# Rotation's pair swap by DMA and its cosine on VectorE, normalisation applied by ScalarE, a plain maximum for unmasked blocks

## What was changed

Three things change, and with them the tick lists. The unit's reduction keeps its masked form for blocks on the diagonal and becomes a plain `tensor_reduce` for the others (4 of 12 units of a head, all 128x512). Both layer normalisations are applied by ScalarE as `x * rstd + (-mean * rstd)`, with two more small operations on GpSimd for the shift. In the rotation, two DMAs write the pairs swapped (odd partitions from even ones and the reverse) in place of VectorE's shuffle, and VectorE multiplies by the cosine in place of GpSimd.

```diff
-COS, SIN, ROT, PART0, REM, PART1, PART2 = 1, 1, 3, 4, 5, 6, 7
+SWAP, SIN, ROT, PART0, REM, PART1, PART2 = 1, 2, 3, 4, 5, 6, 7
...
-UNITS_F = {(1, 0): 3, (4, 0): 0, (1, 1): 2, (2, 0): 2, (3, 0): 0}
+UNITS_F = {(1, 0): 3, (4, 0): 0, (1, 1): 1, (2, 0): 1, (3, 0): 2}
-UNITS_L = [5, 5, 5, 7, 1, 3, 4, 1, 0, 8, 1, 2, 6, 0, 0, 1, 7, 6, 6, 2]
-UNITS_T = [7, 3, 3, 6, 5, 4, 0, 0, 7, 4, 2, 7, 2, 0, 3, 6, 2, 8, 5, 2]
+UNITS_L = [2, 3, 4, 6, 1, 4, 5, 1, 1, 6, 1, 6, 8, 0, 2, 2, 7, 6, 5, 2]
+UNITS_T = [7, 2, 3, 8, 0, 4, 0, 0, 9, 0, 1, 7, 1, 2, 4, 4, 8, 5, 5, 4]
...
-X_LOAD, STATS, AGGR, RSTD, APPLY = 20, 24, 28, 29, 31
+STATS, AGGR, RSTD, APPLY = 20, 24, 25, 27
-LN2_RSTD, LN2_APPLY = {7: 0, 14: 1}, {8: 0, 9: 2, 15: 4, 16: 6}
+LN2_RSTD, LN2_APPLY = {10: 0, 14: 1}, {11: 0, 12: 2, 15: 4, 16: 6}
...
+            def swap_pairs(b, u):                     # SyncE, one tick after the projection
+                n = 8 * b + u
+                sp.wait_ge(prep_ev, prep_at(b, "rope", u))
+                if n > 0:
+                    sp.wait_ge(rp_rot, n)
+                for odd in range(2):
+                    sp.dma_start(swp[odd:P:2, :], raw[1 - odd:P:2, n % 3, :]).then_inc(rp_swp, 16)
...
+            def apply(count, n, src, t, rs_ready, out_ready):      # ScalarE
+                act.wait_ge(rs_ready, 4 * count)
+                a.activation(xn[:, t], src[:, t], ACT.Identity, bias=shift_n[:, n, t:t + 1],
+                             scale=rstd[:, n, t:t + 1]).then_inc(out_ready, 1)
...
             def rotate(b, t):                         # VectorE
...
-                    v.stream_shuffle(swp[:], raw[:, (8 * b + u) % 3], [d ^ 1 for d in range(32)]).then_inc(v_ord, 1)
-                    dve.wait_ge(v_ord, 2 * (8 * b + u) + 1)
-                    v.tensor_tensor(swp[:], swp[:], sin_s[:, c * CW:(c + 1) * CW], ALU.mult)\
+                    v.tensor_tensor(rot[:, u % 2], raw[:, (8 * b + u) % 3], cos_s[:, c * CW:(c + 1) * CW], ALU.mult)\
                         .then_inc(v_ord, 1)
+                    dve.wait_ge(rp_swp, 32 * (8 * b + u + 1))
+                    v.tensor_tensor(swp[:], swp[:], sin_s[:, c * CW:(c + 1) * CW], ALU.mult).then_inc(v_ord, 1)
...
-                v.tensor_tensor_reduce(out=bank, in0=bank, in1=mask[:, off:off + w], scale=1.0,
-                                       scalar=NEG, op0=ALU.add, op1=ALU.max,
-                                       accum_out=mx[:, g % 2, j, u:u + 1]).then_inc(a_free, 1)
+                if i // 4 == c:
+                    v.tensor_tensor_reduce(out=bank, in0=bank, in1=mask[:, off:off + w], scale=1.0,
+                                           scalar=NEG, op0=ALU.add, op1=ALU.max,
+                                           accum_out=mx[:, g % 2, j, u:u + 1]).then_inc(a_free, 1)
+                else:
+                    v.tensor_reduce(out=mx[:, g % 2, j, u:u + 1], in_=bank, axis=AX.X, op=ALU.max)\
+                        .then_inc(a_free, 1)
```

More of the change, by code:

```diff
@@ L57 @@
 PAST, NOW, NEXT, LATER = -1, 0, 1, 2
[L60 to L63, removed]
+BANK7 = {0: ("rope", NEXT, 0), 1: ("v", NEXT, 0), 3: ("rope", NEXT, 1), 5: ("wo", PAST, 0), 6: ("rope", NEXT, 2),
+         7: ("turn", NOW, 1), 8: ("wo", PAST, 1), 9: ("rope", NEXT, 3), 10: ("v", NEXT, 1), 11: ("wo", PAST, 2),
+         12: ("wo", PAST, 3), 13: ("v", NEXT, 2), 14: ("ln2", PAST, 0), 15: ("ln2", PAST, 1), 16: ("v", NEXT, 3),
+         18: ("ln2", PAST, 2), 19: ("ln2", PAST, 3),
          20: ("turn", NOW, 3), 21: ("y", PAST, 0), 22: ("y", PAST, 1), 23: ("rope", NEXT, 4), 24: ("y", PAST, 2),
@@ L149 @@
 PARTS = [(0, slice(0, T), (0, 1), dict(load=25, recip=28, store=29, spread=30, norm=35)),
-         (1, slice(0, CW), (2, 3), dict(load=36, recip=39, store=40, spread=41, norm=43)),
+         (1, slice(0, CW), (2, 3), dict(load=36, recip=39, store=40, spread=41, norm=44)),
          (1, slice(CW, T), (4,), dict(load=43, recip=46, store=47, spread=48, norm=50))]
@@ L221, in program @@
         rstd = sb("rstd", [P, 2, TB])
+        shift_n = sb("shift_n", [P, 2, TB])
         raw = sb("raw", [P, 3, CW])
@@ L268, in program @@
         prep_ev = sem("prep_ev")
-        rp_cos = sem("rp_cos")
+        rp_swp = sem("rp_swp")
         rp_rem = sem("rp_rem")
@@ L420, in tick @@
                         heads(b + whose, t - NX * whose)
+                u = rope_unit(t, SWAP)
+                if u is not None and live(b + NEXT):
+                    swap_pairs(b + NEXT, u)
                 turned = turn_before(b, t)
@@ L429, in tick @@
                         load_stack(b + whose, g, (2 * (t - first), 2 * (t - first) + 1))
-                if t == X_LOAD and live(b + LATER):
-                    load_x(b + LATER)
                 if t == OUT_STORE and live(b + PAST):
@@ L440, in network @@
                     store_heads(b, F_AT - 0.5)
+                if live(b + LATER):
+                    load_x(b + LATER)
             frames(tick, network)
@@ L467, in std @@
                 g.tensor_scalar(r, mv[:, n, blocks, 1], EPS, None, ALU.add).then_inc(rs_ready, 1)
-                pool.wait_ge(rs_ready, 2 * count + 1)
+                pool.wait_ge(rs_ready, 4 * count + 1)
                 g.tensor_tensor(r, r, power[:, blocks], ALU.pow).then_inc(rs_ready, 1)
+                pool.wait_ge(rs_ready, 4 * count + 2)
+                g.tensor_tensor(shift_n[:, n, blocks], mv[:, n, blocks, 0], r, ALU.mult).then_inc(rs_ready, 1)
+                pool.wait_ge(rs_ready, 4 * count + 3)
+                g.tensor_scalar(shift_n[:, n, blocks], shift_n[:, n, blocks], -1.0, None, ALU.mult)\
+                    .then_inc(rs_ready, 1)
             def rope(b, t):
@@ L481, in rope @@
                         .then_inc(rp_rem, 1)
[L482 to L489, removed]
             def split_shift(b, gr):
@@ L585, in split, with norms @@
                     a.activation(parts[:, u % 2, 1], raw[:, (8 * b + u) % 3], ACT.Copy).then_inc(rp_p1, 1)
+            def apply(count, n, src, t, rs_ready, out_ready):
+                act.wait_ge(rs_ready, 4 * count)
+                a.activation(xn[:, t], src[:, t], ACT.Identity, bias=shift_n[:, n, t:t + 1],
+                             scale=rstd[:, n, t:t + 1]).then_inc(out_ready, 1)
+            def norms(b, t):
+                if live(b + PAST) and t in LN2_APPLY:
+                    n, f = LN2_APPLY[t], b + PAST
+                    for q in (n, n + 1):
+                        apply(2 * f + n // 4 + 1, 1, res, q, n2_rs, n2)
+                if live(b + LATER) and APPLY <= t < APPLY + TB:
+                    apply(b + LATER + 1, 0, xn, t - APPLY, n1_rs, n1)
             def copy_out(b, step):
@@ L619, in tick @@
                     exponential(b, t, 1)
+                norms(b, t)
+                if live(b):
                     exponential(b, t, 2)
@@ L686, in aggregate @@
                 ins.then_inc(mv_ready, 1)
[L688 to L692, removed]
             def rotate(b, t):
@@ L697, in rotate @@
                     c = rope_tile(u)[2]
-                    if 8 * b + u > 0:
-                        dve.wait_ge(rp_rot, 8 * b + u)
                     dve.wait_ge(prep_ev, prep_at(b, "rope", u))
-                    v.stream_shuffle(swp[:], raw[:, (8 * b + u) % 3], [d ^ 1 for d in range(32)]).then_inc(v_ord, 1)
-                    dve.wait_ge(v_ord, 2 * (8 * b + u) + 1)
-                    v.tensor_tensor(swp[:], swp[:], sin_s[:, c * CW:(c + 1) * CW], ALU.mult)\
+                    if 8 * b + u >= 2:
+                        dve.wait_ge(rp_rem, 8 * b + u - 1)
+                    v.tensor_tensor(rot[:, u % 2], raw[:, (8 * b + u) % 3], cos_s[:, c * CW:(c + 1) * CW], ALU.mult)\
                         .then_inc(v_ord, 1)
+                    dve.wait_ge(rp_swp, 32 * (8 * b + u + 1))
+                    v.tensor_tensor(swp[:], swp[:], sin_s[:, c * CW:(c + 1) * CW], ALU.mult).then_inc(v_ord, 1)
             def rotated(b, t):
@@ L709, in rotated @@
                     dve.wait_ge(v_ord, 2 * (8 * b + u) + 2)
-                    dve.wait_ge(rp_cos, 8 * b + u + 1)
                     v.tensor_tensor(rot[:, u % 2], rot[:, u % 2], swp[:], ALU.add).then_inc(rp_rot, 1)
@@ L721, in max_unit @@
                 i, c, w = UNITS[u]
-                off = CW + P - w if i // 4 == c else 0
+                off = CW + P - w
                 dve.wait_ge(a_mm, n + 1)
                 bank = ps[:, n % 3, 0:w]
-                v.tensor_tensor_reduce(out=bank, in0=bank, in1=mask[:, off:off + w], scale=1.0,
-                                       scalar=NEG, op0=ALU.add, op1=ALU.max,
-                                       accum_out=mx[:, g % 2, j, u:u + 1]).then_inc(a_free, 1)
+                if i // 4 == c:
[5 more added lines that the diff above has]
+                        .then_inc(a_free, 1)
                 if n % AG == AG - 1:
@@ L761, in norms @@
             def norms(b, t):
[L762 to L765, removed]
                 f = b + LATER
@@ L773, in norms @@
```

(3 more changed lines are left out.)

## What the kernel has to compute

```python
def layernorm(x):                                   # no weights
    return (x - mean(x)) / sqrt(var(x) + 1e-5)
def rope(x, cos, sin):
    x1, x2 = x[..., ::2], x[..., 1::2]
    return x * cos + stack([-x2, x1], -1).reshape(x.shape) * sin
def attn(x):                                        # (8, 1024, 256)
    q, k, v = split(x @ Wqkv)                       # 16 heads of 16
    q, k = rope(q), rope(k)
    att = softmax(where(causal, q @ k.T * 16 ** -0.5, -inf))
    return (att @ v) @ Wo + bo
def ffn(x):
    gf = global_net(x.mean(1)); out = x
    for _ in range(3):
        tf = coupling_net(out)                      # 256 -> 256 -> 128 -> 64 -> 1, gelu
        out = out + (0.1 + r * (0.7 * gf + 0.3 * tf - 0.5) * 2) * twist(out)
    return out
x = x + attn(layernorm(x)); x = x + ffn(layernorm(x))
```

## Where the time went without the edit

| what | before |
|---|---|
| time, median of 3 runs (lowest to highest) | 1868.62 us (1867.41 to 1868.94) |
| the profiled execution: time, span | 1860.76 us, 1859.0 us |
| PE (TensorE matmul) busy, instructions | 1574.3 us (85%), 8384 |
| DVE (VectorE) busy, instructions | 1335.4 us (72%), 4116 |
| ACT (ScalarE) busy, instructions | 1034.4 us (56%), 2039 |
| POOL (GpSimd) busy, instructions | 580.9 us (31%), 830 |
| mean granted TensorE clock, share of full speed | 0.943 |
| 760 to 980 us, busy of 220 us: PE, DVE, ACT, POOL | 196.72, 175.47, 131.90, 76.31 us |
| L488 POOL rot<-raw,cos_s, x64 | 85.6 us, 1337 ns each |
| L703 DVE swp<-swp,sin_s 128x512, x64 | 51.5 us, 805 ns each |
| L656 ACT with a bias, 128x256 from PSUM, x48 | 22.7 us, 473 ns each |
| VectorE's wait for L488 POOL, before L711 | 4.0 us, 2 times |
| stack loads KS<- and QS<-, 128 KB each, issue to landing | 6.8 and 7.3 us |
| DMA QS<-shp in the chain of waits near 766 us | 2.67 us |
| DMA engines' mean busy share, 760 to 980 us | 0.41 |

### Its profile

One profiled execution on the slowest core, in us unless ns is written; L12 is line 12 of the kernel. 1 busy time (PEld: TensorE's weight loads), 2 busy tenths in 40 slices (PEclk: granted clock), 3 DMA queues, 4 the chain that ended last, 5 costly groups with the idle time before them and its releaser, 6 DMA issues.

```text
span 1859.0 us, 26289 instructions
## 1 busy us (share of the span) xinstructions
PE 1574.3 (85%) x8384; PEld 666.5 (36%) x8384; DVE 1335.4 (72%) x4116; ACT 1034.4 (56%) x2039; POOL 580.9 (31%) x830
## 2 busy tenths in 40 slices
PE   3479888898889888998889988998898988798866
PEld 1124324443234333443334333443334432243232
DVE  3488698777887788877877688877887677576123
ACT  1126656555656466655656466565766466465723
POOL 3534253401643035411544026410534016110300
PEclk9669989999999999999999999999999999899978
DMA  2715725342364135451363234551363222600300
GB/s 87 121 47 86 128 68 93 77 79 31 112 110 92 26 82 108 90 89 24 119 102 79 46 71 104 98 98 21 108 102 83 35 59 93 92 24 1 104 14 23
DMA packets 103035, 140.61 MB, mean 76 GB/s; under 512 B 14192, under 2 KB 66544, under 8 KB 102896
## 3 DMA queue, kind: packets, MB, share of 16 engines
q1 hardware_dynamic: 102896, 138.92, 37.4%
HBM read 87.23 MB, written 50.86 MB: 74 GB/s over the span
## 4 chain that ended last, share of the span: by engine, by line
PE 46%; DVE 24%; DMA 10%; ACT 9%; POOL 4%; issue 4%; SPq 2%; POOLq 0%; ACTq 0%; DVEq 0%
PE ps L836 45%; DVE ps L725 10%; DMA recip_dram<-den 4%; ACT prob L602 3%; DMA rec<-recip_dram 2%; DMA QS<-q_parts_dram 2%; ACT raw L664 2%; DVE rec L814 2%; DVE oT L819 1%; DVE rec L815 1%; DVE oT L817 1%; DVE mx L725 1%; ACT raw L659 1%; DVE stats L680 1%; DMA QS<-shp 1%
## 5 line engine op out<-in xcount | busy, mean ns | idle before, releaser
L725 DVE CUSTOM_DVE_ANT_0 ps<-ps,mask 128x512 f32<-128x512 f32 (+3 forms) x1536 | 821.1, 582 | 312.0 <-PE ps L836 308.4
L602 ACT ACTIVATE prob<-ps 128x512 f32<-128x512 f32 (+1 forms) x1280 | 644.6, 559 | 241.5 <-PE ps L836 237.2
L836 PE MATMUL ps<-KS,QS 96*128 96x512 bf16 (+3 forms) x1536 | 469.4, 345 | 119.0 <-DVE mx L725 92.8
L508 POOL TENSOR_SCALAR_AFFINE_SELECT prob<-prob 128x256 f32<-128x256 f32 (+1 forms) x384 | 193.2, 506 | 991.4 <-ACT prob L602 991.0
L836 PE MATMUL ps<-QS,KS 99*128 99x512 bf16 (+3 forms) x1536 | 437.3, 339 | 68.0 <-ACT prob L602 37.8
L836 PE MATMUL ps<-prob,V 128*32 128x512 f32 (+3 forms) x3072 | 325.1, 511 | 31.6 <-ACT osb L594 20.5
L836 PEld LDWEIGHTS ps<-KS,QS 96*128 96x128 bf16 x1536 | 144.8, 100 | 511.9 <-DVE mx L725 315.8
L836 PEld LDWEIGHTS ps<-QS,KS 99*128 99x128 bf16 x1536 | 143.9, 100 | 256.1 <-ACT prob L602 144.2
L725 DVE DVE_READ_ACCUMULATOR2_ANT mx<- 128x1 f32 x1536 | 215.8, 140 | 0.2
L836 PE MATMUL ps<-oT,w_s 128*128 128x512 f32 x384 | 190.5, 619 | 0.0
L836 PE MATMUL ps<-prob,w_s 64*128 64x256 f32 (+2 forms) x576 | 158.1, 475 | 8.5 <-ACT prob L656 4.6
(11 more groups left out here) (83 smaller groups left out, 1421.9 us busy)
## 6 DMA issues: line engine op xcount, KB each, us to landing
KS<-k_parts_dram SPq DMA_DIRECT2D x192, 128.0 KB, 6.8
QS<-q_parts_dram SPq DMA_DIRECT2D x192, 128.0 KB, 7.3
q_parts_dram<-parts SPq DMA_DIRECT2D x32, 384.0 KB, 3.2
k_parts_dram<-parts SPq DMA_DIRECT2D x32, 384.0 KB, 2.9
heads_dram<-osb SPq DMA_DIRECT2D x24, 512.0 KB, 3.5
xn<-in_x SPq DMA_DIRECT2D x8, 1024.0 KB, 8.5
res<-in_x SPq DMA_DIRECT2D x8, 1024.0 KB, 6.9
out_y<-res SPq DMA_DIRECT2D x8, 1024.0 KB, 7.4
```

The lines of the kernel that those rows point to most:

```text
L508: g.affine_select(out=block_in, in_=block_in, compare_op=ALU.is_ge, fill=0.0, base=0, pattern=[[0, 2], [0, n], [1, P]], channel_multiplier ...
L602: a.activation(prob[:, buffer(b, step, pair), h % 2, 0:w], ps[:, s_bank(n), 0:w], ACT.Exp, scale=float(D) ** -0.5).then_inc(s_free, 1)
L725: v.tensor_tensor_reduce(out=bank, in0=bank, in1=mask[:, off:off + w], scale=1.0, scalar=NEG, op0=ALU.add, op1=ALU.max, accum_out=mx[:, g ...
L836: return t_.matmul(dst, lhsT, rhs, start=first, stop=last)
```

## On the chip

The edit cost 3.6% of the run time.

| what | after | before, same chip |
|---|---|---|
| time, median (lowest to highest) | 1933.5 us (1928.56 to 1936.77) | 1868.01 us (1865.85 to 1868.94) |
| ratio, 95% interval | 1.036, 1.0333 to 1.0386 | |
| the profiled execution: time, span | 1928.56, 1926.6 us | 1860.76, 1859.0 us |
| PE, DVE, ACT, POOL busy | 1600.3, 1234.4, 1093.4, 528.5 us | 1574.3, 1335.4, 1034.4, 580.9 us |
| mean granted TensorE clock | 0.930 | 0.943 |

What follows compares the result with a forecast made beforehand. TensorE was taken to bound most of the frame, with VectorE close behind. About 15 us off the chain's units plus 35 us of TensorE's waits, less 8 us for ScalarE, gave 42 us less: 1827 us, between 1790 and 1857 us.

Steps and rivals of the forecast that it cites:

- nearly neutral on VectorE: Rotation on VectorE: the shuffle's 48.3 us go, 64 cosine products at about 805 ns bring 52 us.
- The counter-case: Rotation: VectorE stands at swaps queued behind stack loads, costing TensorE 1 us per piece, about 1885 us; chance of slower 0.08.
- The gain of 42 us from less work on VectorE: Whole kernel: about 15 us off the chain's units, 35 us off TensorE's waits, 8 us given back to ScalarE.
- 170 ns less for 512 units or 87 us: Unmasked maximum units on VectorE: the plain reduction saves 170 ns on each of 512 units, 87 us.
- 1170 us: VectorE's work in all: falls from 1335 to about 1170 us, most of it not on the path.
- ScalarE's normalisation: Normalisations moved to ScalarE: 128 instructions of about 473 ns add 61 us there, giving back about 8 us.
- 35 us forecast: TensorE's 92.8 us of waits for VectorE's units: about 35 us go, since VectorE works off its backlog sooner.
- TensorE's 1574 us: TensorE's work: it keeps its 1574 us, so most of VectorE's saving is not on the path.

## Looking back

### Why the prediction was wrong

The main cause of the slowdown is the swap by DMA at the first two of the eight pieces of each sequence (a piece is one projection with its rotation). Its transfer queues behind stack loads, VectorE stands 10.5 us a frame in front of the sine, and the maximum units and the clearing of PSUM bank 7 stand behind it in program order. Two things show it. With VectorE's shuffle back for these two pieces alone the kernel took 1882.5 us in place of 1933.5 us, which is 48 of the 70 us that the new rotation costs. (Kernels are compared by their ratios to the kernel before on the same chip, with 1865 us for 1, so that differences can be some us off those of the times.) And the loss lies there in time. The table has the time from ScalarE's copy of piece 0 to that of piece 2, the rest of the frame, and the sum, each the mean of frames 3 to 7:

| kernel | pieces 0 and 1 | rest of the frame | sum |
|---|---|---|---|
| the change | 37.9 us | 185.6 us | 223.5 us |
| whole rotation as before | 25.1 us | 187.7 us | 212.8 us |
| shuffle for pieces 0 and 1 alone | 27.2 us | 188.4 us | 215.6 us |
| shuffle for all pieces, cosine on VectorE, tick 2 | 26.9 us | 194.8 us | 221.7 us |
| the same at tick 1 | 25.2 us | 185.7 us | 210.9 us |

The change loses 12.8 us a frame at the first two pieces and nothing in the rest.

The second cause is the place. The change has VectorE's rotation work one tick later than the kernel before. With the shuffle back for all pieces at that later tick, and no swap by DMA at all, the kernel still took 1918.6 us, 55 us above the kernel before, and it loses elsewhere, 7.1 us a frame outside the first two pieces. The same work one tick earlier took 1854.3 us. With the old rotation otherwise untouched the tick cost 13 us. So taking every swap off the DMA helps little by itself: what stands on VectorE at the later tick, a wait or work, holds up TensorE, and the parts do not add up to one sum. The swap by DMA with the sine at the earlier tick was not tried.

**The rotation was called nearly neutral on VectorE.** This is the step that failed. It compared busy time, 48 us of shuffle gone against 52 us of cosine come, and the size of the cosine was right: 50.3 us measured. But it priced neither the wait that the DMA puts into VectorE's program order nor the tick at which the work stands. With the whole rotation as before, and all else of the change kept, the kernel took 1859.4 us; the new one costs 70 us. The cosine on VectorE costs only where it stands: with cosine, shuffle and sine all on VectorE it cost nothing at the earlier tick, and at the later one 45 us, by the ratios of 1918.6 us and of 1875.5 us with the cosine on GpSimd.

**The counter-case had the right mechanism, and was given too little weight, 0.08.** It said that VectorE stands at the swapped piece behind stack loads of about 7 us, at 1 us for each of 64 pieces, and gave about 1885 us; its own terms, 1827 + 64, make 1891 us. Measured: 12 pieces in six frames at 5.3 us each, 63.3 us, and nothing at the pieces away from the stack loads. That 64 us is near both this and the 70 us found is luck, since neither the count nor the price of a piece is right. The rows to see it were there: the swaps of pieces 0 and 1 fall into ticks 1 and 4, between stack loads at ticks 0 to 5, and a stack load took 6.8 to 7.3 us to land. In the six frames those swaps landed 7.6 to 10.6 us after the second issue, and VectorE was ready for them after 2.8 to 5.7 us.

**The gain of 42 us from less work on VectorE did not come.** With the rotation as before, the other parts together made the kernel 0.2% faster, which its interval does not part from nothing. Two steps failed here.

The first is the size. A masked unit was priced at 717 + 140 ns and the plain one at 687 ns (683 measured), 170 ns less for 512 units or 87 us. But the 140 ns of reading the accumulator and the end of each instruction overlap the next one: from start to start it is 0.65 against about 0.60 us, and all units together keep VectorE busy 24 us less, not 87. That is most of the reason why VectorE's busy time fell to 1234.4 us and not to 1170 us. ScalarE's normalisation was under-sized too, 613 ns against 473 ns forecast, 74 us in place of 61.

The second is the path. TensorE's wait for the units fell by 53 us in the kernel with the old rotation (35 us forecast), but the waits for the network's Gelu, the heads' copy, the shift's DMA, the exponentials and V's copy rose by 55.6 us together. Behind the network's second layer the same wait only changed its name: 25.2 us for a unit and 3.9 us for the Gelu before, 24.2 us for the Gelu after the lists took one of two units away there. ScalarE was idle before these Gelus, so its added work is not their cause. Whether it lengthened the other waits was not tried by itself.

**TensorE's 1574 us were taken as fixed.** In the change they are 1600.3 us for the same 8384 matmuls, at a mean granted clock of 0.930 in place of 0.943. Behind each of the twelve stands of 4.1 to 6.7 us the granted clock is 0.50 to 0.59 for the next 3 us, most of the time the 1.2 GHz level, so a wait costs more than its length. Against the kernel with the old rotation the span grew by 72.9 us, of which 25.5 us are busy time and 47.4 us idle time of TensorE.

### What to carry to other kernels

A DMA that takes work off an engine in the middle of its program gives that engine a wait, and the price is the slowest landing, not the median of 2.2 us: look at what else goes into the queue in those very ticks. The place of work can matter more than its amount: 50 us of cosine more cost nothing at one tick, and moving the same three instructions to the next tick cost 66 us. A wait that is taken from TensorE is a gain only if the next releaser is ready sooner; read the second and third line of the waits before counting it. And the length of an instruction in a profile is not its price where the next one starts before it ends: take the distance from start to start.

### What the runs showed of the hardware

**The landing of a small DMA depends on what was issued before it.** The same 128 KB within SBUF took 2.2 us in the middle and 10.6 us at the most, with the DMA share at 1.07 to 1.09 in the stretch of the long one. The Trainium skill says in "DMA: Bandwidth & Descriptors", section "Queues, rings and completion order", that on each DMA engine descriptors of an issuing engine's row are consumed in ring order. The trace fits it: in the last six frames every landing of 7.6 us or more is of a piece whose swap follows stack loads, while swaps away from them landed in 2.0 to 4.9 us. It does not part the order in the queue from the DMA engines being full. Whether issuing the swap from another engine would have spared the wait was not tried; the same page says, in "Issuing engines are not separate DMA queues", that this saves only the issue time, and no run here shows it.

**A product on VectorE with both inputs in SBUF tripled in length beside GpSimd.** The multiplication of the heads by their reciprocals, 128x1024, took 3.85 us in this stretch of the change:

```profile
732.39 0.42 POOL L509 TENSOR_TENSOR shp<-shf,shp 32x128 bf16<-32x128 f32 x1
732.54 3.85 DVE L763 TENSOR_TENSOR oT<-oT,rec 128x1024 f32<-128x1024 f32 x1
732.78 1.41 POOL L529 TENSOR_TENSOR res<-res,bo_s 128x256 f32<-128x256 f32 x2
734.15 1.15 POOL L492 TENSOR_TENSOR parts<-raw,parts 128x512 bf16<-128x512 f32 x1
```

Its mean was 1243 ns with the whole rotation as before and 1223 ns with cosine, shuffle and sine at tick 1, but 2789 to 3036 ns in the four kernels that have the cosine on VectorE at tick 2. That is at least 12.4 us over the eight of them. Three GpSimd operations run wholly inside it here. They kept their usual lengths, and VectorE's instruction ended 1.1 us after the last of them, in five frames alike, which is about what it takes alone. The Trainium skill says in "SBUF — State Buffer", section "Who interferes with whom", that a VectorE instruction with two SBUF inputs contends with a GpSimd instruction that reads SBUF, as an exclusive lock. The traces agree with it: here VectorE stood until GpSimd was through. Where VectorE's instruction starts first, as with cosine, shuffle and sine at tick 1, it is the GpSimd cast beside it that takes 1.24 us (0.43 us in the mean), and VectorE takes its 1.22 us.
